# Top-64 attention: contiguous feature order, ranks summed on TensorE, first contests ahead of the counts, masks in the eviction, inverse by Ln and Exp

## The diff under test

The weights' columns are ordered by head and then feature. The absolute value moves to ScalarE, and the one reduction per tile to one for all. For the ranks, all four groups' key rows are expanded first; engines write comparison tables as f16, and TensorE sums them. The first group's contests run ahead of its masks and scores, in two sets of banks. `before` sums each block by itself, and VectorE adds the earlier ones. The causal triangle is multiplied into the masks by VectorE at the eviction, for all four heads of a group. The reciprocal becomes Ln and Exp on ScalarE, whose function table is loaded at the start. Several copies change engine, and some tiles have one buffer instead of two. The core of the diff:

```diff
...
+                for m in range(NG):
...
+                    t.matmul(ps[4 + m % 2][:, :], sel[:, m, HD:HD + P], kt[:, :], start=True, stop=True).then_inc(s["kfp"], 1)
+                def spread_keys(m, i):
...
+                    t.matmul(ps[i][:, :], all_one[r, :], kf[r, m, :], start=True, stop=True).then_inc(s["kr"], 1)
+                def add_beaten(m, x):
...
+                    for c in range(TB):
+                        for i in (x, x + 2):
+                            ins = t.matmul(ps[4 + m % 2][R * i:R * i + R, :], to_first, beats[:, i, c, :], start=False,
+                                           stop=(x == 1 and c == TB - 1), skip_group_check=True)
+                for m in range(NG + 1):
+                    for x in range(2):
+                        if m < NG:
+                            spread_keys(m, x)
+                            spread_keys(m, x + 2)
+                        if m >= 1:
+                            add_beaten(m - 1, x)
...
-                        t.matmul(bank[:, :], identh, late[:, None, :].broadcast_to([P, TB, P]), start=True, stop=False, skip_group_check=True)
...
+                    base = 4 * (n % 2) if m == 0 else 0
...
-                    for T in range(1, TB):
-                        for j in range(T):
-                            for x in range(2):
-                                for i in range(G):
+                    for j in range(TB - 1):
+                        for x in range(2):
+                            for i in range(G):
...
+                for n in range(2 * TB):
+                    contest(0, n // TB, n % TB)
+                before(0)
                 for i in range(G):
                     seen(0, i)
-                for n in range(2 * TB):
-                    contest(0, n // TB, n % TB)
-                    if n % 2:
-                        score(0, n // 2)
-                before(0)
+                for jt in range(TB):
+                    score(0, jt)
+                    if jt == 0:
+                        front(0, 2)
...
+                a.preload_act_table_set("natural_log_exp_and_others")
...
+                    a.activation(ab[:, c, :], ps[c][:, 0:3 * P], ACT.Abs)
...
-                        a.activation(junk[:, 1, c % 2, :], ps[2 + i % 2][:, :], ACT.Sign, scale=-1.0,
-                                     bias=kap[:, c, h:h + 1], accum_out=rk[:, c, h:h + 1]).then_inc(s["ac"], 1)
+                            a.activation(beats[:, i, c, :], ps[i][:, :], ACT.Sign, bias=kap[:, 1, c, h:h + 1])\
+                                .then_inc(s["ca"], 1)
...
+                def invert(m):
+                    a.wait_ge(s["wg"], m + 1)
+                    a.activation(ot[:, m, :], ps[0][:, :], ACT.Ln).then_inc(s["lz"], 1)
+                    a.wait_ge(s["lz"], m + 1)
+                    a.activation(ot[:, m, :], ot[:, m, :], ACT.Exp, scale=-1.0).then_inc(s["rz"], 1)
...
-                    grouped = lambda x: x.rearrange("p (g f h) -> p g h f", f=HD, h=H)
+                    grouped = lambda x: x.rearrange("p (g h f) -> p g h f", f=HD, h=H)
...
+                        v.tensor_scalar(beats[:, i, c, :], ps[i][:, :], kap[:, 0, c, h:h + 1], None, ALU.is_gt)\
+                            .then_inc(s["cd"], 1)
...
-                    v.tensor_scalar(ee[:, p % 3, i % 2, :, :], bank2(2), 0.0, 1.0 / 1024, ALU.max, ALU.mult).then_inc(s["ed"], 1)
+                    v.scalar_tensor_tensor(out=by_block(ee[:, p % 3, i % 2, :, :]), in0=by_block(bank2(2 * (i % 2))),
+                                           scalar=1.0 / 1024, in1=upto[:, None, :].broadcast_to([P, 2 * TB, P]),
+                                           op0=ALU.mult, op1=ALU.mult).then_inc(s["ed"], 1)
...
+                        v.tensor_tensor(ct[:, j, :], ps[j][:, :], ct[:, j - 1, :], ALU.add).then_inc(s["ctd"], 1)
...
-                    v.reciprocal(ot[:, m, :], ps[0][:, :]).then_inc(s["rz"], 1)
...
```

More of the change, by code:

```diff
@@ L1113, in load_late @@
         counting = inner.enter_context(nc.sbuf_tensor("sa_counting", [P, 2, P], F32))
-        half = inner.enter_context(nc.sbuf_tensor("sa_half", [P, 6 * P], F32))
+        half = inner.enter_context(nc.sbuf_tensor("sa_half", [P, 6 * P + 32], F32))
         s = semaphores(nc, inner, "counting_loaded")
@@ L1629, in sparse_attention @@
     KEEP = 64
-    LOWEST = -3e38
+    LOWEST, HIGHEST = -3e38, 3e38
     G3 = 3 * H
@@ L1633, in sparse_attention @@
     X, XT, ps = w.X, w.XT, w.ps
-    W, Wo, desc, heads = (env.w["sa_" + n] for n in ("w", "wo", "desc", "heads"))
+    W, Wo, desc = (env.w["sa_" + n] for n in ("w", "wo", "desc"))
     ident16, mask = (env.sa_counting[:, i, :] for i in range(2))
[L1636 to L1639, removed]
+    upto, ones, identh = (env.sa_half[:, x * P:(x + 1) * P] for x in range(3))
+    to_against = lambda x: env.sa_half[:, (3 + x) * P:(4 + x) * P]
+    fixed, to_first = env.sa_half[0:1, 5 * P:6 * P], env.sa_half[:, 6 * P:6 * P + R]
+    sel, col, all_one = env.w["sa_sel"], env.w["sa_cols"], env.w["sa_ones"]
+    index = col[:, 1:1 + TB]
     scale = HD ** -0.5
@@ L1715, in _ @@
                         ins.then_inc(s["cn"], 1)
[L1717 to L1725, removed]
+                for m in range(NG):
+                    if m < 2:
+                        t.wait_ge(s["tke"], 2)
+                    else:
+                        t.wait_ge(s["kfe"], m - 1)
+                    t.matmul(ps[4 + m % 2][:, :], sel[:, m, HD:HD + P], kt[:, :], start=True, stop=True).then_inc(s["kfp"], 1)
@@ new lines, in spread_keys @@
+                def spread_keys(m, i):
+                    t.wait_ge(s["kfe"], m + 1)
+                    if m == 0:
+                        t.wait_ge(s["pje"], TB)
+                    else:
+                        t.wait_ge(s["ca" if i < 2 else "cd"], TB * (2 * (m - 1) + i % 2 + 1))
+                    r = slice(R * i, R * i + HD)
+                    t.matmul(ps[i][:, :], all_one[r, :], kf[r, m, :], start=True, stop=True).then_inc(s["kr"], 1)
+                def add_beaten(m, x):
+                    if x == 0:
+                        t.wait_ge(s["kfe"], NG)
+                        if m >= 2:
+                            t.wait_ge(s["rse"], m - 1)
+                        t.matmul(ps[4 + m % 2][:, :], fixed, ones[0:1, None, :].broadcast_to([1, TB, P]), start=True, stop=False,
+                                 skip_group_check=True)
+                    t.wait_ge(s["ca"], TB * (2 * m + x + 1))
+                    t.wait_ge(s["cd"], TB * (2 * m + x + 1))
+                    for c in range(TB):
+                        for i in (x, x + 2):
+                            ins = t.matmul(ps[4 + m % 2][R * i:R * i + R, :], to_first, beats[:, i, c, :], start=False,
+                                           stop=(x == 1 and c == TB - 1), skip_group_check=True)
+                    ins.then_inc(s["ra" if x == 0 else "rb"], 1)
@@ new lines, in q_rows @@
+                def q_rows(m, bank):
+                    t.matmul(bank[:, :], sel[:, m, HD:HD + P], qt[:, :], start=True, stop=False)
+                    t.matmul(bank[:, :], sel[:, m, 0:P], mxn[:, :], start=False, stop=True).then_inc(s["qfp"], 1)
+                for m in range(NG + 1):
[5 more added lines that the diff above has]
+                            add_beaten(m - 1, x)
@@ L1727, in turn_group @@
+                t.wait_ge(s["ce"], 2)
+                t.wait_ge(s["mxn"], 1)
+                q_rows(0, ps[6])
                 def turn_group(bank, src, start, done):
@@ L1758, in front @@
                         turn_group(ps[3], lambda at: flat(qss)[:, at:at + P], G * m, "qsp")
-                        t.wait_ge(s["k2a"], m + 1)
+                        t.wait_ge(s["k2e"], 2 * m + 2)
                         turn_group(ps[1], lambda at: flat(kss)[:, at:at + P], G * m, "ksp")
-                        t.wait_ge(s["k2d"], m + 1)
-                        t.matmul(ps[2][:, :], sel[:, m, HD:HD + P], kt[:, :], start=True, stop=True).then_inc(s["kfp"], 1)
                         t.wait_ge(s["qme"], m + 1)
[L1764 to L1767, removed]
+                        if m >= 1:
+                            q_rows(m, ps[0])
                 def seen(m, i):
-                    if i % 2 == 0:
+                    n = G * m + i
+                    if m == 0:
+                        t.wait_ge(s["ctd"], 2)
+                        t.wait_ge(s["wd"], 2 * TB)
+                    elif i % 2 == 0:
                         t.wait_ge(s["qfe"], m + 1)
@@ L1792, in contest @@
                     n = 2 * TB * m + TB * x + j
-                    if x == 0 and j == 0:
-                        t.wait_ge(s["ea"], 2 * m + 2)
-                        t.wait_ge(s["ed"], 2 * m + 2)
-                    else:
+                    base = 4 * (n % 2) if m == 0 else 0
+                    if n == 0:
+                        t.wait_ge(s["qme"], 1)
+                        t.wait_ge(s["qwe"], 1)
+                        t.wait_ge(s["k2e"], 2)
```

(178 more changed lines are left out.)

169 lines of the change are left out of this document (76 added, 93 removed).

## The computation

```python
k_keep = 64
feature_keep = 1            # ceil(8 * 64 / 512)
q, k, v = (sparsify(proj(w), feature_keep) for w in (wq, wk, wv))   # largest |feature| of a head stays
scores = einsum('bhqd,bhkd->bhqk', q, k) / sqrt(8)
scores = where(causal, -inf, scores)
vals, idx = top_k(scores, 64)                                # ties: the earlier key
attn = softmax(scatter(-inf, idx, vals), axis=-1)
out = einsum('bhqk,bhkd->bhqd', attn, v) @ wo
```

## Baseline

| | before |
|---|---|
| time, median of 3 (lowest to highest) | 4304.98 us (4301.59 to 4307.78) |
| profiled execution: its time, its span | 4299.63 us, 4297.8 us |
| busy share of the span: TensorE, VectorE, ScalarE, GpSimd | 77%, 60%, 35%, 23% |
| granted TensorE clock, mean | 0.775 |
| the layer in the first pass, from the trace | 1992 to 2276 us: 284 us |
| contest eviction, VectorE (L2147), 128 of them | 1,222 ns each |
| contest eviction, ScalarE (L1967), 128 of them | 1,022 ns each |
| masking matmul of `seen` (L1783), 128 columns by 512 | 0.39 us each, two per head |
| reciprocal of the sums (L2160), 16 of them | 3,357 ns each |

### One profiled run, no edit

How to read it: one execution, slowest core, us unless ns; L and a number is a source line. 1 busy time by engine, 2 the same in 40 slices (tenths; PEclk the granted TensorE clock), 3 DMA queues, 4 the chain that set the end, 5 groups by cost and what they waited for, 6 DMA issues and landing times. The chain is left out here.

```text
span 4297.8 us, 46693 instructions
## 1 busy us (share of the span) xinstructions
PE 3323.8 (77%) x17220; PEld 1645.6 (38%) x17220; DVE 2589.1 (60%) x3923; ACT 1509.4 (35%) x2373; POOL 989.0 (23%) x585
## 2 busy tenths in 40 slices
PE   5888888888677896686797686797686796686796
PEld 1222222222255564344344344344344344344344
DVE  2888888888877333546444646544646544646544
ACT  3445544445232332313432313432313432312532
POOL 1666666666500000112000112100111100111100
PEclk7889888888766898787676796766796666796767
DMA  1000000000000002000000100000100000100000
GB/s 46 1 1 11 1 1 11 1 1 1 2 2 3 23 20 89 24 1 1 1 1 35 48 1 1 1 1 22 61 1 1 1 1 5 78 1 1 1 1 11
DMA packets 21974, 54.78 MB, mean 13 GB/s; under 512 B 7630, under 2 KB 13105, under 8 KB 19710
## 3 DMA queue, kind: packets, MB, share of 16 engines
q1 hardware_dynamic: 21758, 51.91, 3.3%
HBM read 50.85 MB, written 1.05 MB: 12 GB/s over the span
## 5 line engine op out<-in xcount | busy, mean ns | idle before, releaser
L238 POOL TENSOR_TENSOR mamba_states<-mamba_states,mamba_c_of_state 128x1024 f32<-128x1024 f32 x256 | 601.3, 2353 | 393.0 <-DVE mamba_states L203 393.0
L203 DVE TENSOR_TENSOR_SCAN mamba_states<-mamba_da,bank 128x1024 f32<-128x1024 f32 x256 | 584.7, 2284 | 7.9
L285 ACT ACTIVATE mamba_da<-bank 128x1022 f32<-128x1022 f32 x256 | 261.5, 1022 | 571.0 <-PE bank L392 456.3
L380 PE MATMUL bank<-mamba_dtu,mamba_selectors 32*128 32x512 f32 x1024 | 379.6, 745 | 56.4 <-DVE mamba_states L203 56.4
L165 DVE TENSOR_TENSOR bank<-bank,mamba_b_of_state 128x1024 f32<-128x1024 f32 x256 | 311.6, 1217 | 152.9 <-PE bank L380 152.0
L392 PE MATMUL bank<-mamba_dt,mamba_a_of_state 32*128 32x512 f32 x1024 | 380.3, 739 | 3.6 <-ACT mamba_da L285 3.6
L801 POOL MEMSET x3context_t_three_times<- 128x9 f32 x4 | 0.4, 105 | 926.2 <-POOLq L2187 926.2
L2147 DVE TENSOR_SCALAR sa_won<-bank 128x1024 f16<-128x1024 f32 x128 | 156.5, 1222 | 76.2 <-PE bank L1801 76.2
L380 PEld LDWEIGHTS bank<-mamba_dtu,mamba_selectors 32*128 32x128 f32 x1024 | 103.4, 210 | 218.2 <-DVE mamba_states L203 116.8
L2155 DVE SCALAR_TENSOR_TENSOR sa_exp<-bank,sa_exp 128x1024 f32<-128x1024 f32 (+3 forms) x128 | 105.0, 820 | 122.4 <-PE bank L1856 122.4
L1980 ACT ACTIVATE sa_exp<-bank 128x1024 f32<-128x1024 f32 (+3 forms) x128 | 90.0, 703 | 246.2 <-PE bank L1832 245.6
(11 more groups left out here) (477 smaller groups left out, 6992.4 us busy)
## 6 DMA issues: line engine op xcount, KB each, us to landing
lt_decay<-in_lt_decay SPq DMA_DIRECT2D x4, 4096.0 KB, 15.7
gm_w<-in_gm_w SPq DMA_DIRECT2D x8, 1024.0 KB, 5.8
moe_w<-in_moe_w SPq DMA_DIRECT2D x18, 256.0 KB, 2.8
lt_wq<-in_lt_wq SPq DMA_DIRECT2D x4, 1024.0 KB, 18.3
mamba_w_x_and_taps<-in_mamba_taps SPq DMA_DIRECT2D x4, 640.0 KB, 4.0
lt_rope<-in_lt_rope SPq DMA_DIRECT2D x4, 512.0 KB, 16.3
lt_wo<-in_lt_wo SPq DMA_DIRECT2D x4, 512.0 KB, 20.5
mamba_w<-in_mamba_w SPq DMA_DIRECT2D x4, 404.0 KB, 4.3
```

Source lines behind the costliest of these rows:

```text
L203: v.tensor_tensor_scan(hs[:, g % RH, :, :].rearrange("p f s -> p (f s)"), dA[:, g % RD, :, :].rearrange("p f s -> p (f s)"), psU(g).rearra ...
L238: p.tensor_tensor(h, h, Cn[:, task % 2, None, :].broadcast_to([P, 2, S]), ALU.mult).then_inc(s["m_hc"], 1)
L285: a.activation(dA[:, i % RD, :, 1:S], psA[:, :, 1:S], ACT.Exp).then_inc(s["m_da"], 1)
L380: ins = t.matmul(psU(i)[:, j, :], sU[rows, q, :], dtu[rows, k % 2, f, :], start=True, stop=True)
```

## Measured

The kernel now needs 2.7% less time.

| | before | after |
|---|---|---|
| time, median (lowest to highest) | 4306.11 us (4301.59 to 4307.78) | 4191.4 us (4187.88 to 4193.07) |
| ratio to before, 95% interval | | 0.9734 (0.9717 to 0.9751) |
| profiled execution: its span | 4297.8 us | 4186.1 us |
| busy share: TensorE, VectorE, ScalarE, GpSimd | 77, 60, 35, 23% | 78, 60, 36, 24% |
| granted TensorE clock, mean | 0.775 | 0.771 |

What follows compares the result with a forecast made beforehand. It took TensorE to bound the group loop's end, short hand-overs the lead-in and VectorE the ranking. About 15 us lead-in plus 23 loop made 38 per pass, 152 in all, rounded to 150: 4155 us, range 4095 to 4220.

Steps and rivals of the forecast that it cites:

- features shorter by 7, ranking begins 2 later: Lead-in, per pass: contiguous feature steps and less VectorE work save about 7 us; the ranking starts 2 us later.
- the ranking itself, "gain as zero": Lead-in: VectorE-limited ranking loses accumulator reads, gains row expansion first and summing by TensorE; gain taken as zero.
- ranks to contests, 21 us down to 6: Lead-in, per pass: the 21 us between ranking and contests, with VectorE working 9.34, shrink to about 6.
- contests faster, half the counts, but masks, counts and scores behind them: Lead-in, per pass: first eight contests save 6.5 us, halved counts 2.4; masks, counts and unoverlapped scores add some 14.
- loop of head groups: Group loop, per pass: about 7 us saved for each of three groups and 2 for the last, 23 in all.
- 2 us for each reciprocal: Group loop, per group: the 3.36 us reciprocal becomes two ScalarE passes of about 0.6, saving 2 us.
- Halving the count products: Group loop, per group: half of 48 count matmuls go, saving 2.4 us.
- The masks: Group loop, per group: masks added in the eviction save about 2 us.
- The way to a slower time, a loop at clock 0.5: Group loop: emptier TensorE granted 0.5 instead of about 0.70, four passes ending at 4385 us; chance of slower 0.04.

## Looking back

### Why the forecast held in direction and missed the ranking

The kernel before took 4306.11 us and the changed one 4191.4, ratio 0.9734; 4155 was forecast, range 4095 to 4220. The main cause of the 115 us is the loop over head groups, and in it TensorE's own work: the loop took 188.0 us before and 163.35 after in the second pass (about 93 us less over all four), and TensorE was busy for 165.08 us of it before and 143.59 after. Its groups of products in that loop that went or shrank, before (count, busy us, mean ns):

```profile
L1813 PE MATMUL bank<-sa_won,sa_k_one_hot 128*32 128x512 f16 x144 | 12.6, 522 | 4.3 <-DVE sa_won L2147 4.3
L1783 PE MATMUL bank<-sa_half 128*128 128x512 f16 x24 | 9.7, 406 | 0.2
L1762 PE MATMUL bank<-sa_k_t,sa_sel 128*128 128x512 f32 x6 | 5.1, 949 | 0.0
```

and after:

```profile
L1864 PE MATMUL bank<-sa_won,sa_k_one_hot 128*32 128x512 f16 x72 | 8.3, 628 | 4.3 <-DVE sa_won L2211 4.3
```

The products that added the causal mask (9.7 us) are gone, the expansion of the key rows (5.1 us) has moved ahead of the loop, and the count products fell from 12.6 to 8.3 us. For the masks this is read from the traces; they were not put back alone. Of what was put back alone in the changed kernel, the reciprocal costs most: with VectorE's reciprocal in place of Ln and Exp it took 4278.11 us, 87 more. That is its price there and not shown to be its share of the 115: the kernel before has the same division, and its loop was granted 0.73, against 0.69 with the reciprocal put back. The lead-in brought about 23 us in four passes, because its new ranking lost 38 of the 61 that its other parts won.

Step by step, in us per pass, measured in the second one:

| step of the forecast | forecast | measured |
|---|---|---|
| features shorter by 7, ranking begins 2 later | -5 | -6.1 (33.06 to 27.00) |
| the ranking itself, "gain as zero" | 0 | +9.8 (21.54 to 31.30) |
| ranks to contests, 21 us down to 6 | -15 | -15.7 (22.30 to 6.60) |
| contests faster, half the counts, but masks, counts and scores behind them | +5 | +6.2 (22.30 to 28.45) |
| loop of head groups | -23 | -24.7 (188.00 to 163.35; -21 to -25 over the passes) |
| sum | -38 | -30.5 (287.20 to 256.70) |

The step that failed is the ranking. The forecast read that VectorE limited it (22.44 of 23 us busy, clock 0.95), took away the accumulator reads, added TensorE's row spreads and sums, and called the gain zero. It did not price TensorE: half a group of heads costs it 2.08 + 1.89 us at the clock that it was granted, 0.56, against 2.73 us of evictions. So the limit moved from VectorE to TensorE and the stretch grew by 9.8 us, about 38 in four passes, the whole distance from 4155 to 4191. The runs bear it out. With the old ranking put back alone the kernel took 4150.65 us, 41 less, the fastest time of these runs, and its ranking 22.4 us. With the keys spread in f16, so that TensorE has less to do and nothing else is relieved, it took 4172.17 and its ranking 23.25 us, of which VectorE was busy for 23.02.

The forecast gave the old stretch's clock, 0.95, and none for the new one. With spreads of 8 rows, in f32 as in f16, the stretch was granted 0.56; with spreads of 128 rows 0.94. The kernel with 128-row spreads gained 3.4 us in the ranking and nothing in the whole (4192.86 us): in three of four passes its loop, which is not edited, took 167 us at 0.70 where the changed kernel took 163 to 164 at 0.72.

The loop was right in its sum, but not as a sum of independent terms, and partly by luck: as far as they can be read singly, its terms were off both ways. "2 us for each reciprocal" is right for the step: 0.60 + 0.63 us stand where 3.36 stood. Yet undoing it cost 87 us instead of 32. With six idle products filling TensorE's wait for each division the kernel took 4222.16, so 56 of the 87 us went when those gaps, behind which the clock fell, were filled; the traces show 46 of them in the loop. The same eight products of a projection took 2.08 us without the fill and 1.16 with it. That the remaining 31 come near the 32 of the direct term is chance in part: only about 23 us lie in the loop, the rest in unchanged code behind the layer. Halving the count products was forecast at 2.4 us a group, about 38 in all; undoing it cost 25, of which 17 lie in the layer, 1.1 a group. The masks were forecast at about 2 us a group, and TensorE's products for them took 3.2 (9.7 for three groups).

The way to a slower time, a loop at clock 0.5, did not come: 0.73 before, 0.72 after. The emptied TensorE kept its clock in the changed kernel; with the reciprocal put back it was granted 0.69.

### What to carry to other kernels

Before moving an accumulation to TensorE, add up TensorE's work at its low clock and compare it with what the other engine needs for the same step; a stretch's old clock is not the new stretch's. A short serial step that TensorE waits for can cost more than its length, when the products behind it run slower: shorten it, or give TensorE something to do. Price several savings together by undoing one at a time; their prices do not add, and the price of undoing a step in the new kernel need not be what it won over the old one. Before crediting a run's total to its edit, compare the stretches that the edit left alone.

### What the runs showed of the hardware

- How long TensorE was busy did not tell its clock: 27.42 of 31.30 us busy went with 0.56, 23.09 of 27.89 with 0.94, and 16.42 of 22.42 with 1.00. These are three versions of the ranking: the first has spreads of 8 rows, the others of 128. Why the others are granted more is left open by these runs.
- Code that no edit touches, from the layer's end to just ahead of its next start, took 355.93 us at clock 0.77 in the second pass of the changed kernel and 362.20 at 0.76 in that of the one with the reciprocal. In this loop of passes a few us per pass, some 20 in the whole, can thus come or go outside the place of an edit. The kernel with 128-row spreads lost its gain in that way: about 10 us in its unedited loop and 8 behind the layer, over four passes.
- Six idle products of 512 columns in each of 16 waits, 1.47 us each time, made a kernel 56 us faster (4278.11 to 4222.16).
